# A graph layer's last groups take their table chunk, with spare matmuls and smaller final pieces

**Profiler page.** The page is one execution under the profiler, slowest core; times in us unless marked ns, Lnnn a source line. Parts: engine busy times, 40 slices in busy tenths (PEclk is TensorE's granted clock), DMA queues, the critical chain, the costliest instruction groups (busy, mean ns, idle before and its releaser), DMA issues.

```text
span 1796.0 us, 74403 instructions
## 1 busy us (share of the span) xinstructions
PE 1663.0 (93%) x26166; PEld 1303.4 (73%) x26166; DVE 1426.1 (79%) x3104; ACT 828.1 (46%) x1487; POOL 1329.6 (74%) x1398
## 2 busy tenths in 40 slices
PE   3299999999999999999999999999999999999877
PEld 3277777777777777777777777777777777777666
DVE  7688888888887877777887788788778877878864
ACT  6654445544545444444544444444444444445311
POOL 7677777777777777777777777777777777777762
PEclk9599999999999999999999999999999999999955
DMA  8244444444444444444444444444344344444311
GB/s 203 62 100 99 95 93 95 94 97 93 96 89 87 96 89 87 90 87 90 90 96 88 83 92 89 90 89 92 84 88 97 89 86 90 88 89 90 77 31 37
DMA packets 235015, 161.61 MB, mean 90 GB/s; under 512 B 147253, under 2 KB 210693, under 8 KB 234801
## 3 DMA queue, kind: packets, MB, share of 16 engines
q1 hardware_dynamic: 161940, 76.27, 19.6%
q10 hardware_dynamic: 28970, 62.16, 13.1%
q0 software_dynamic: 44064, 22.65, 10.2%
HBM read 154.05 MB, written 6.77 MB: 90 GB/s over the span
## 4 chain that ended last, share of the span: by engine, by line
POOL 62%; issue 22%; PE 7%; SPq 2%; DVE 2%; DMA 2%; ACT 1%; POOLq 1%; ACTq 0%; DVEq 0%
POOL f_x L566 62%; PE ps L885 2%; PE ps L859 1%; PE ps L940 1%; SPq L496 1%; DMA xr<-in_x 1%; PE ps L866 1%; POOLq L595 1%; DVE q L1125 1%; PE ps L844 1%; ACT q L650 0%; ACT acc L684 0%; ACT f_edge L674 0%; PE ps L867 0%; ACTq L691 0%
## 5 line engine op out<-in xcount | busy, mean ns | idle before, releaser
L566 POOL DMA_INDIRECT f_x<-in_x,f_src x1377 | 1318.3, 957 | 426.9 <-issue 416.4
L885 PE MATMUL ps<-qf,qr 125*128 125x320 bf16 x3720 | 766.0, 299 | 0.0
L1125 DVE TENSOR_TENSOR q<-ps,f_sa 128x1344 f32<-128x1344 f32 (+1 forms) x522 | 605.9, 1202 | 8.2
L885 PE MATMUL ps<-qr 125*128 125x320 bf16 x1860 | 557.5, 300 | 0.0
L885 PEld LDWEIGHTS ps<-qf,qr 125*128 125x128 bf16 x3720 | 353.9, 98 | 132.3
L859 PE MATMUL ps<-q,f_x 128*32 128x84 f32 (+1 forms) x12528 | 356.2, 248 | 66.6 <-DVE q L1125 63.4
L859 PEld LDWEIGHTS ps<-q,f_x 128*32 128x32 f32 x12528 | 275.0, 111 | 156.0 <-DVE q L1125 86.5
L697 ACT ACTIVATE f_th<-f_sc 128x6 f32<-128x6 f32 x261 | 53.4, 204 | 667.7 <-DVE f_sc L1102 667.7
L732 ACT ACTIVATE qr<-q,iota_neg 125x1280 bf16<-125x1280 f16 x186 | 253.5, 1363 | 87.6 <-PE ps L885 50.0
L1098 DVE TENSOR_TENSOR f_prod<-ps,f_x 128x198 f32<-128x198 f32 x261 | 94.5, 362 | 238.1 <-DMA f_x<-in_x,f_src 125.7
L866 PE MATMUL ps<-wz,f_z 128*126 128x32 f32 x2088 | 280.7, 279 | 0.0
(11 more groups left out here) (124 smaller groups left out, 894.6 us busy)
## 6 DMA issues: line engine op xcount, KB each, us to landing
q<-source_places ACTq DMA_DIRECT2D x186, 320.0 KB
f_rows<-edge_relation SPq DMA_DIRECT2D x261, 144.0 KB
f_rhs<-q_table SPq DMA_DIRECT2D x1554, 9.2 KB
f_x<-in_x,f_src POOLq DMA_INDIRECT x1377
f_rows<-edge_window_row SPq DMA_DIRECT2D x261, 48.0 KB
f_src<-in_src_cols SPq DMA_DIRECT2D x254, 3.0 KB, 2.0
q_table<-q SPq DMA_DIRECT2D x5, 643.1 KB
out<-qr SPq DMA_DIRECT2D x5, 280.0 KB
```

Source lines behind the costliest of these rows:

```text
L566: return nc.gpsimd.indirect_dma_start(into, None, table, bass.IndirectOffsetOnAxis(ap=index, axis=0))
L885: last = nc.tensor.matmul(table_ps[o % SUMS], f_hot[:, o % HOTS, t * P:(t + 1) * P], x3[a][:, t * HW:(t + 1) * HW], start=(n == 0), stop=( ...
L1125: nc.vector.tensor_tensor(f_w[:, k % 2, lo:hi, 1:NB + 1, :], vq_ps[k % 2][:, lo:hi, 0:NB].rearrange("p c (b o) -> p c b o", o=1).broadcast ...
```

**Starting point.**

- median of 3 runs: 1795.27 us (1794.06 to 1796.03)
- profiled execution, its own time: 1797.86 us
- span of its profile: 1796.0 us
- busy: PE, DVE, POOL, ACT: 93%, 79%, 74%, 46%
- chain that ended last: POOL, issue, PE: 62%, 22%, 7%
- last gather issued: 1745.98 us
- last `add_h`: 1762.32 to 1762.60 us
- transposes of the accumulator: 1762.87 to 1784.67 us
- last division of the norm ends: 1792.30 us

**Task.**

```python
x_s = x[src]; c = w_comp[etype]                              # 86 relations, 16 bases
msg = einsum('eb,ebo->eo', c, einsum('ei,bio->ebo', x_s, weight))
a = tanh(relu(sum((x_s @ A1_w.T + A1_b) * (x[dst] @ A2_w.T + A2_b + rel_emb[etype]), -1) / sqrt(32)))
nei = segment_sum(a[:, None] * msg, dst)
curr = x[src[last edge of each node]] @ self_loop_weight
h = relu(where(in_degree > 0, nei + curr, 0))
return layernorm(x + h)                                      # over the 32 features
```

**Change tried.**

- Groups 8, 9 and 10 of the last turn take their sixth chunk from the table, so that GpSimd gathers five chunks for each; the list of table places is four rows longer.
- TensorE gets spare matmuls (`fill`), whose results nobody reads: 20, 20, 28 and 10 after groups 8 to 11 of the last turn, and 3, 2 and 4 between the steps behind it.
- The last group is worked in four chunks in one part instead of six in two, and TensorE does `weigh` of the group before it ahead of its `scatter`.
- The accumulator is transposed in 10 blocks of 10 tiles instead of 20 of 5, and the norm goes in pieces of 20, 20, 20, 20, 10 and 10 tiles instead of five of 20. VectorE divides the last three pieces, GpSimd the first three, and the third piece is stored after the fourth.

```diff
-    HB = 5
+    HB = 10
-    NPIECE = 5
-    PT = NT // NPIECE
-    DVE_DIVIDES = range(2, NPIECE)
+    PIECE_ENDS = (20, 40, 60, 80, 90, 100)
+    NPIECE = len(PIECE_ENDS)
+    DVE_DIVIDES = range(3, NPIECE)
+    STORE_ORDER = (0, 1, 3, 2, 4, 5)
...
-    NROW = TURNS * SLOTS
+    LAST_TAKEN = ENDG - 3
+    NROW = TURNS * SLOTS + LAST_TAKEN - SLOTS + 2
+    FILLS = {SLOTS: 20, SLOTS + 1: 20, SLOTS + 2: 28, SLOTS + 3: 10}
...
+        def z_parts(k, last):
+            return ((0, ZBANK),) if last else (((0, ZBANK), (ZBANK, FC)), ((0, FC - ZBANK), (FC - ZBANK, FC)))[k % 2]
+        def piece_tiles(n):
+            return slice(PIECE_ENDS[n - 1] if n else 0, PIECE_ENDS[n])
+        def placed_rows(last):
+            return ZBANK * WIN if last else PLACES
...
         def taken(i, k, peel, end):
-            if target not in TAKEN or (peel and k < SLOTS) or (end and k >= SLOTS):
+            if target not in TAKEN or (peel and k < SLOTS) or (end and k > LAST_TAKEN):
...
-                        for c in range(LASTC if end and k == groups - 1 else FC - 1 if k in TAKEN else FC):
+                        for c in range(LASTC if end and k == groups - 1 else FC if taken(i, k, False, end) is None else FC - 1):
                             gather(f_x[:, k % SLOTS, c, 0:D], x, f_src[:, k % SLOTS, c:c + 1]).then_inc(gathered[k % SLOTS], 16)
...
-                copy_z(NG - 1, ENDG - 1, False)
                 copy_h(NG - 2, ENDG - 2, False)
-                copy_h(NG - 1, ENDG - 1, False)
+                copy_z(NG - 1, ENDG - 1, False, True)
+                copy_h(NG - 1, ENDG - 1, False, True)
...
+            def fill(count):
+                for _ in range(count):
+                    nc.tensor.matmul(table_ps[0], f_hot[:, 0, 0:P], x3[0][:, 0:HW], start=True, stop=True)
...
+                        if end and k in FILLS:
+                            pe.wait_ge(picked, taken(i, SLOTS, False, True) + 1)
+                            fill(FILLS[k])
...
-                turn(TURNS, ENDG, False, True)
+                turn(TURNS, ENDG - 1, False, True)
+                weigh(NG - 2, ENDG - 2)
+                scatter(NG - 1, ENDG - 1, False, True)
+                place(NG - 3, ENDG - 3)
                 place(NG - 2, ENDG - 2)
-                weigh(NG - 1, ENDG - 1)
-                place(NG - 1, ENDG - 1)
+                fill(3)
+                weigh(NG - 1, ENDG - 1, True)
+                fill(2)
+                place(NG - 1, ENDG - 1, True)
+                fill(4)
                 pe.wait_ge(h_added, NG)
                 pe.nop()
             for b in range(NH):
                 if b >= 6:
                     pe.wait_ge(y_ready, b - 5)
                 for j in range(HB):
-                    last = nc.tensor.transpose(ps[b % 6][0:NPART, j * D:(j + 1) * D], accT[:, b * TB * NPART + j:(b + 1) * TB * NPART:TB], ident[HP:HP + D, HP:HP + D])
+                    block = b * (HB // TB) + j // TB
+                    last = nc.tensor.transpose(ps[b % 6][0:NPART, j * D:(j + 1) * D], accT[:, block * TB * NPART + j % TB:(block + 1) * TB * NPART:TB], ident[HP:HP + D, HP:HP + D])
```

More of the change, by code:

```diff
@@ L131, in build @@
     NZ = N // ZB + 1
-    assert SLOTS % RS == 0 and SLOTS % 2 == 0 and 0 < LASTC <= FC and PLACES <= P and KL <= P and R < QP and QW_ROWS >= WIN and N == NPART * NT == GC * NT and E == GC * GN and N % ZB == 0 and NT % QB == 0 and NT % HB == 0
+    assert SLOTS % RS == 0 and SLOTS % 2 == 0 and 0 < LASTC <= FC and PLACES <= P and KL <= P and R < QP and QW_ROWS >= WIN and N == NPART * NT == GC * NT and E == GC * GN and N % ZB == 0 and NT % QB == 0 and NT % HB == 0 and HB % TB == 0 and PIECE_ENDS[-1] == NT and all(t % HB == 0 for t in PIECE_ENDS)
     assert QROW <= P and SLOTS % 2 == 0 and HSPAN == 2 * NPART * TB and SLOTS <= ENDG <= 2 * SLOTS and NTAKEN % VR == 0 and NTAKEN % HOTS == 0 and NTAKEN % SUMS == 0 and SLOTS % CYCLE == 0 and all(k % CYCLE < 3 for k in TAKEN) and 4 * NTAKEN == 3 * SLOTS and 3 * HT == 30
@@ L135, in build @@
     assert 2 * FC == 3 * ZBANK and 2 * LBANK * EPP <= 1024 and EP <= EPP
+    assert ENDG == SLOTS + 5 and LAST_TAKEN % SLOTS in TAKEN and 0 < LASTC <= ZBANK and NROW % 2 == 0 and SLOTS + NROW < NG
     assert EP <= P and EFULL == EP - 1 and EQ <= EFULL and NT % 2 == 0
@@ L278, in build @@
         ps = [psum(f"ps{i}", [P, 512], F32) for i in range(8)]
-        z_part = [((0, ZBANK), (ZBANK, FC)), ((0, FC - ZBANK), (FC - ZBANK, FC))]
+        def z_parts(k, last):
[4 more added lines that the diff above has]
+            return ZBANK * WIN if last else PLACES
         vq_ps = [ps[4 + k][:, 0:FC * CK].rearrange("p (c k) -> p c k", c=FC) for k in range(2)]
@@ L394, in node_rows @@
         def node_rows(ap, t):
-            return ap[:, t].rearrange("p (t o) -> p t o", o=1).broadcast_to([NPART, PT, D])
+            return ap[:, t].rearrange("p (t o) -> p t o", o=1).broadcast_to([NPART, t.stop - t.start, D])
         def divide(engine, n):
-            t = slice(n * PT, (n + 1) * PT)
+            t = piece_tiles(n)
             engine.tensor_tensor(y2[:, t, :], y[:, t, :], node_rows(var, t), ALU.mult).then_inc(out_ready[n], 1)
@@ L546, in _ @@
             out_rows = node_blocks(out)
-            for n in range(NPIECE):
+            for n in STORE_ORDER:
                 sp.wait_ge(out_ready[n], 1)
+                t = piece_tiles(n)
                 for lo, hi in spray(NPART):
-                    sp.dma_start(out_rows[lo:hi, n * PT // TB:(n + 1) * PT // TB, :],
-                                 y2[lo:hi, n * PT:(n + 1) * PT, :].rearrange("p (b t) d -> p b (t d)", t=TB)).then_inc(out_stored, 16)
+                    sp.dma_start(out_rows[lo:hi, t.start // TB:t.stop // TB, :],
+                                 y2[lo:hi, t, :].rearrange("p (b t) d -> p b (t d)", t=TB)).then_inc(out_stored, 16)
             sp.wait_ge(out_stored, 16 * NPIECE * len(spray(NPART)))
@@ L697, in tanh, with copy_z @@
                 nc.scalar.activation(f_th[:, k % 2, :], f_sc[:, k % 2, :], ACT.Tanh, scale=SCALE).then_inc(tanh_ready, 1)
-            def copy_z(g, k, first):
+            def copy_z(g, k, first, last=False):
                 act.wait_ge(scattered, g + 1)
@@ L702, in copy_z @@
                     act.wait_ge(weighed, g - 1)
-                for lo, hi in z_part[k % 2]:
+                for lo, hi in z_parts(k, last):
                     bank, at = z_at(k, lo)
@@ L706, in copy_z, with copy_h @@
                                    bank[:, at:at + (hi - lo) * ZC].rearrange("p (c b n) -> p c b n", c=hi - lo, b=JB + 1)).then_inc(z_copied, 1)
-            def copy_h(g, k, first):
+            def copy_h(g, k, first, last=False):
                 act.wait_ge(weighed, g + 1)
@@ L711, in copy_h @@
                     act.wait_ge(placed, g)
-                nc.scalar.copy(f_h[:], hw_ps[k % 2]).then_inc(h_copied, 1)
+                nc.scalar.copy(f_h[0:placed_rows(last), :], hw_ps[k % 2][0:placed_rows(last), :]).then_inc(h_copied, 1)
             def root(n):
                 act.wait_ge(var_ready, n + 1)
-                t = slice(n * PT, (n + 1) * PT)
+                t = piece_tiles(n)
                 nc.scalar.activation(mean[:, t], var[:, t], ACT.Sqrt, bias=eps[0:NPART, 0:1], scale=1.0 / D).then_inc(std_ready, 1)
@@ L845, in lookup, with scatter @@
                 last.then_inc(vq_ready, 1)
-            def scatter(g, k, peel):
+            def scatter(g, k, peel, last=False):
                 if not (peel and k < 1):
@@ L852, in scatter @@
                     pe.wait_ge(h_copied, g - 1)
-                for h in range(2):
+                for h, (start, stop) in enumerate(z_parts(k, last)):
                     pe.wait_ge(w_ready, 2 * g + h + 1)
-                    for c in range(*z_part[k % 2][h]):
+                    for c in range(start, stop):
                         bank, at = z_at(k, c)
@@ L858, in scatter, with weigh, place @@
                             lo = 0 if j == 0 else WIN
-                            last = nc.tensor.matmul(bank[j * D:(j + 1) * D, at + lo:at + ZC], f_x[:, k % SLOTS, c, 0:D],
+                            done = nc.tensor.matmul(bank[j * D:(j + 1) * D, at + lo:at + ZC], f_x[:, k % SLOTS, c, 0:D],
                                                     fw2[:, k % 2, c, j * JB * WIN + lo:(j + 1) * JB * WIN + WIN], start=True, stop=True)
-                last.then_inc(scattered, 1)
-            def weigh(g, k):
-                pe.wait_ge(z_copied, 2 * g + 2)
+                done.then_inc(scattered, 1)
+            def weigh(g, k, last=False):
+                rows = placed_rows(last)
+                pe.wait_ge(z_copied, 2 * g + len(z_parts(k, last)))
                 for b in range(JB):
-                    nc.tensor.matmul(hw_ps[k % 2], f_z[:, k % 2, 1 + b].rearrange("p c n -> p (c n)"), wz[:, b, :], start=(b == 0), stop=False)
-                nc.tensor.matmul(hw_ps[k % 2], f_z[0:D, k % 2, 0].rearrange("p c n -> p (c n)"), ws[:], start=False, stop=True).then_inc(weighed, 1)
```

(28 more changed lines are left out.)

**After the run.** The edit hardly moved the run time (-0.41%).

The changed kernel takes 1788.32 us (median of 6 runs, 1785.52 to 1788.95) against 1795.18 us for the kernel before (6 runs, 1794.06 to 1796.14). The ratio is 0.9959, with a 95% interval from 0.9947 to 0.9972: faster by 6.9 us by the medians, 10 us less than was forecast. The profiled execution took 1787.76 us, its span 1785.9 us.

A forecast was written before the change was run, and what follows sets the result against it. GpSimd's gathers were taken to set the pace up to the last one, with a serial tail of some 50 us behind. Gains of 3.8 + 6 + 4.5 + 2.5, about 17 us, gave 1778.5 us, between 1772 and 1786.

The forecast's parts named there:

- three gathers fewer: GpSimd's gathers in the last turn: the path up to the last gather ends about 3.8 us earlier.
- last spread to last `add_h`: Last group, 12.0 us before: spread 0.8 us shorter, remaining steps 4.5 us at full clock; about 6 us go.
- transposes of the accumulator: TensorE's transposes, 21.8 us before: about 11 at full clock, put at 17, a gain of 4 to 5 us.
- from the last transpose to the end: Norm, last transpose to last division: 7.6 us before, 5 with a piece of 10 tiles, gain 2 to 3 us.
- That the clock would fall in the transposes: TensorE in the transposes: full clock probably lost after some microseconds, so 17 us rather than about 11.
- That the spare matmuls lie in waits: TensorE's fills in the last turn: they lie in waits; slower, about 1800 us, only if on the path at half clock.
- That the clock holds through the last groups: TensorE behind the last spread: full clock assumed for the 6 us gain, 4 at half; lost before the transposes, 1784 us.

**Why the prediction was right in direction and wrong in size.**

The forecast was 1778.5 us, between 1772 and 1786; the kernel takes 1788.32 us. It was put together from four gains. What each was worth:

| term | forecast | measured |
|---|---|---|
| three gathers fewer | 3.8 | 3.7 alone, 4.0 in the change |
| last spread to last `add_h` | 6 | 3.8; counted from the last gather, 2.9 |
| transposes of the accumulator | 4 to 5 | 0.0 |
| from the last transpose to the end | 2 to 3 | 1.3 |

**The main cause of what was gained** is the gathers: GpSimd sets the pace up to the last of them, and the 66 gathers of the last turn took 81.55 us where 69 took 85.57. The rest is the time from the last gather to the last add, 2.9 us shorter, and the smaller last pieces of the norm, 1.3 us. That is 8.2 us in the traces; 6.9 us by the medians, with an interval from 5.0 to 9.5. With the gathers alone changed the kernel went from 1795.64 to 1792.48 us; in its trace the gathers gave 3.7 us and the time behind them was already 1.5 us shorter, with the clock full for longer (0.93 against 0.50 from 1740 to 1750 us). **The main cause of the miss** is the transposes: 4 to 5 us were counted on there, and nothing came. Of the 10 us by which the forecast was off, 4.5 lie there, about 3 between the last gather and the last add and 1.2 in the norm.

**Three gathers fewer end GpSimd's path about 3.8 us earlier: right.** With them left out and nothing else changed the gathers of the last turn took 3.73 us less, at the same 1.26 us for each, so that the added table matmuls and picks held none of them back.

**The transposes: wrong, and the largest miss.** The prediction read 21.8 us at a granted clock of 0.50 as a time set by the clock, and expected about 11 us at full clock, 17 with the clock falling on the way. The hundred transposes took 21.79 us after the change, although the clock was at 1.00 in their first microsecond. With bursts of spare matmuls between the blocks, ten transposes still took 2.34 us in the stretches where the clock was 1.00. With neighbouring nodes instead of every fifth they took 1.27 us at that clock, and the load of one took 184 ns instead of 305. So at full clock the pitch of the transposes is set by the load of the stationary operand, 125 floats each 20 bytes from the next. The row that could have warned was in the trace of before: the weigh matmuls, whose 126 columns lie without gaps, took 1.91 us for eight at half clock, 0.24 us each, no faster than the transposes, and 1.04 us at full clock. At half clock a load without gaps and the transposes' load thus took about the same, and the duration could not say which limit held; which one sets 0.218 us at half clock stays open. The Trainium skill, page SBUF — State Buffer, section "Door 1: The DMA port swizzle (why `[64,N]` ≈ `[32,N]`)", says that accesses within one 16-byte line run at full bandwidth and each step to a new line costs extra; the 2.34 against 1.27 us agree with it in direction, as a step of 20 bytes leaves at most one float on a line.

**That the clock would fall in the transposes: right, but it cost nothing there.** TensorE was busy without a gap, and the granted clock was 1.00 in the first microsecond, 0.72 in the second and 0.50 behind it. The Trainium skill, page TensorE: Matmul & The Clock Gate, section "Part 4: PE-mode transpose", says that transposes do not count as busy for the clock as matmuls do; these rows agree, and so does the kernel before, where 21.8 us of transposes left the clock at 0.50.

**That the spare matmuls lie in waits: wrong for the late ones.** The ten that stand ahead of the `weigh` of the next to last group held the last scatter back: it started 1.54 us behind the end of its spread, and 0.27 us in a kernel without the late ones. Three more stood ahead of the last weigh, 0.4 us (1751.24 to 1751.65). They cannot simply be left out: without the late ones the clock fell to 0.50 behind the scatter, the rest of the last group took 5.92 instead of 5.08 us, and the kernel came to 1787.22 us, within the spread of the change.

**From the last spread to the last add, 6 us less: 3.8.** The smaller spread gave its 0.8 us; what follows it was put at 4.5 us and took 6.6 (1747.15 to 1753.77). In it are the 1.3 and 0.4 us of the late spare matmuls, and a wait that none of them makes: TensorE stood 1.24 us for the positions that VectorE makes only after an earlier add. Of the 3.8 us about one is lost again ahead of the spread, so that 2.9 are left from the last gather on: VectorE started on the rows of the next to last group 3.5 us after the start of their last gather, where it had been 2.45 us in the kernel before. In the five profiled kernels with spare matmuls that took 2.9 to 4.0 us, in the three without them at most 2.6; why is not shown.

**That the clock holds through the last groups: right in the profiled execution, but not in every one.** Without any spare matmul the clock fell ahead of the last groups, the time from the last gather to the last add was 15.85 us instead of 13.76, and the kernel took 1789.46 us. But with all the spare matmuls in place, in the kernel that differs only in the order of GpSimd's divisions, the clock fell to 0.50 in the last group, the spare matmuls themselves ran at half clock, and that time was 15.89 us. So about 2 us hang on the clock in that stretch, and the spare matmuls as placed do not secure them.

**From the last transpose to the last division: right in kind, half in size.** Forecast were 5 us from the last transpose to the last division, measured 6.3, before 7.6. GpSimd centres the last piece only behind a division of an earlier one, but putting those divisions last gained nothing (1788.63 us): they then ran beside VectorE's, which took twice as long. The Trainium skill, page SBUF — State Buffer, section "SBUF: two separate sides", says that VectorE and GpSimd share a pair of ports as an exclusive lock, against VectorE's operations with two inputs in SBUF as well. The trace agrees: VectorE's division took 1.64 us beside GpSimd's and 0.82 alone.

What stays open is how much of the 1.1 us between the kernel without spare matmuls and the change is real, as the intervals of the two overlap, and what makes the clock fall in one execution and not in the next.

**What to carry to other kernels.**

A duration at half clock is no evidence that the clock sets it: before a full clock is counted on, look for a row of the same operation at either level, or for another limit that gives the same pitch, such as the step of the operand. Work put in to hold a clock stands in an in-order queue; each piece is to be priced as if it were on the path, against what the operations behind it gain at the full clock, operation by operation, and the clock is to be looked at in more than one execution. When two engines share the last stage, count their operations that overlap at the length that they have side by side, not alone.

**What the runs showed of the hardware that was not expected.**

- Float transposes with a stationary operand of 125 columns take about 0.22 us each at a granted clock of 1.00 and of 0.50 alike when the columns lie 20 bytes apart (2.27 and 2.18 us for ten); without gaps ten take 1.20 us at 1.00. The load of one takes 305 ns in the first case at either clock, 184 ns in the second.
- Transposes without a gap between them let the clock fall from 1.00 to 0.50 within their first two microseconds. Between bursts of 20 matmuls of 320 columns, blocks of ten left it at 1.00 in the run with neighbouring nodes, and at 0.66 to 1.00 in the run with every fifth node, where a block takes 2.27 us instead of 1.20.
- The same spare matmuls held the clock at 1.00 to the end of the last group in two of four profiled executions; in the other two it fell in the last 1 to 4 us of that group, to 0.50 and 0.53.
- An elementwise operation of VectorE took 1.64 instead of 0.82 us beside one of GpSimd of 1.26 us, and GpSimd's centring of ten tiles 1.17 instead of 0.72 us beside one of VectorE.
